# Masked minima and maxima that write scores to SBUF, exponentials in place there, and turned copies shared with VectorE

### What does this kernel compute?

```python
# block 0: attention with two causal softmaxes
attn = softmax(where(causal, A1, min)) - lam * softmax(where(causal, A2, min))
# block 0: feed-forward
quant_mask = argmax(einsum('bl,lxy->bxy', x @ m1, m2) + mb, -1)   # 8 blocks of 64
mid = relu(einsum('ai,aji->aj', x, w1p[j, quant_mask]))
# block 1: attention, 16 heads of 64
weights = softmax(where(tril, q @ k / 8, -1e9))
# block 1: each of two local layers, 8 heads of 64
q, k = l2norm(q) * q_scale, l2norm(k) * k_scale     # then rotated
# windows of 64 queries against the window before and their own, 128 keys
mask = (i < j) | (i > j + WINDOW) | (j == -1)
attn = softmax(where(mask, -max, 8 * q @ k))
```

### What was edited?

The masked minimum of the full attentions writes its output to `probs` in SBUF and not back into the bank, and the exponential works in place in `probs`; the next scores wait for the minimum. In the local layers the mask products and their bf16 tables are gone: a masked maximum per tile of 128 queries adds a table from SBUF, writes `probs`, and the exponential works in place. `probs` has 8 slots for 6. In block 1 VectorE copies the turned tile of the second head of each pair, ScalarE that of the first. The local layers' first window takes 128 keys, of which the table masks the later ones, and `v` itself as values, so that a fill of `vs` with zeros falls away. The argmax layer has two logit banks and two buffers of candidates, and GpSimd does one of its products. To make room, `w0` lies in the tile of the local layers' weights and `xpos` in that of the argmax layer's, so these loads wait for the end of that layer in both streams. All lists in `ORDER` are new.

```diff
-PROB_SLOTS, TURN_SLOTS = 6, 4
+PROB_SLOTS, TURN_SLOTS = 8, 4
 # loads
-            for part in ("masks", "ffn0", "layer1", "local"):
+            for part in ("masks", "ffn0", "layer1"):
                 issue(sp, part)
+            for st in streams:
+                sp.wait_ge(st.f_out.sem, st.f_out.at(1))
+            issue(sp, "local")
 # pe_scores
-                pe.wait_ge(st.exped.sem, st.exped.at(2 * cell, r))
+                pe.wait_ge(st.maxed.sem, st.maxed.at(2 * cell, r))
 # pe_local
-                        pe.wait_ge(st.exped.sem, st.exped.at(2 * i, r))
-                    for p in range(2):
+                        pe.wait_ge(st.maxed.sem, st.maxed.at(3 * i - 1, r))
+                    for g in range(2 * NT):
+                        k0 = max(HALF * (g - 1), 0)
                         for e in range(2):
                             half = slice(HALF * e, HALF * e + HALF)
-                            pe.matmul(st.bank(e)[HALF * p:HALF * p + HALF, :], identb[half, half], bands[half, P * p:P * p + N], start=True, stop=False)
...
+                                            st.k[half, i, k0:k0 + P], start=True, stop=True)
 # act_exp
-                ins = act.activation(st.probs[:, slot % PROB_SLOTS, at:at + n], st.bank(e)[:, at:at + n], ACT.Exp, bias=st.nm[:, col:col + 1], scale=-1.0,
+                part = st.probs[:, slot, at:at + n]
+                ins = act.activation(part, part, ACT.Exp, bias=st.nm[:, col:col + 1], scale=-1.0,
                                      accum_out=...)
 # act_attention (act_local likewise)
-                    for e in range(2):
-                        act_copy_turned(act, st, A, r, i - 1, e)
-                        yield
+                    act_copy_turned(act, st, A, r, i - 1, 0)
+                    yield
 # dve_max
+            slot = 2 * cell + e
+            if slot >= PROB_SLOTS:
+                if s:
+                    dve.wait_ge(st.joined.sem, st.joined.at(i - 1))
+                else:
+                    turns_in.wait_full(dve, st, "p", r, (slot - PROB_SLOTS) // (2 * A.parts), e)
...
-                ins = dve.tensor_tensor_reduce(out=part, in0=part, in1=causal[:, N - n:], ...)
+                ins = dve.tensor_tensor_reduce(out=st.probs[:, slot % PROB_SLOTS, at:at + n], in0=st.bank(e)[:, at:at + n], in1=causal[:, N - n:], ...)
 # dve_attention (dve_local likewise)
+                if 1 <= i <= CELLS:
+                    dve_copy_turned(dve, st, A, r, i - 1, 1)
+                    yield
 # dve_local
-                        ins = dve.tensor_reduce(st.peak[:, 4 * e:4 * e + 4], st.bank(e).rearrange("p (t n) -> p t n", n=P), AX.X, ALU.max, negate=True)
+                        for t in range(NT):
+                            ins = dve.tensor_tensor_reduce(out=st.probs[:, slot % PROB_SLOTS, t * P:(t + 1) * P], in0=st.bank(e)[:, t * P:(t + 1) * P],
+                                                           in1=bands[:, min(t, 1) * P:min(t, 1) * P + P], op0=ALU.add, op1=ALU.max, scale=1.0, scalar=-BIG,
+                                                           accum_out=st.peak[:, 4 * e + t:4 * e + t + 1])
 # argmax layer, TensorE
-                pe.matmul(st.bank(1), st.lrT[:, t * P:(t + 1) * P], m2[:, :], start=True, stop=True).then_inc(st.f_logit.sem, 1)
+                    pe.matmul(st.bank(1 + t % 2), st.lrT[:, t * P:(t + 1) * P], m2[:, :], start=True, stop=True).then_inc(st.f_logit.sem, 1)
```

More of the change, by code:

```diff
@@ L81, in host_tables @@
     band = np.where((c[None, :] >= a[:, None]) & (c[None, :] <= a[:, None] + WIN), 0.0, NEG).astype(f)
-    first = np.where(c[None, :] < HALF, NEG, band).astype(f)
+    first = np.where(c[None, :] <= a[:, None], 0.0, NEG).astype(f)
     quarters = (i[:, None] // 32 == np.arange(4)[None, :]).astype(f)
@@ L87, in host_tables @@
         "rope": rope, "xpos": xpos, "ident": np.eye(P, dtype=f),
-        "causal": causal, "bands": np.concatenate([first] + [band] * NT, 1), "quarters": quarters,
+        "causal": causal, "bands": np.concatenate([np.where(i[:, None] < HALF, first, band), band], 1), "quarters": quarters,
         "shift": np.concatenate([down, carry], 1), "rev": (FX - np.arange(FX)).astype(f)[None, :],
@@ L258, in adaln_kernel @@
         turns_in = Turns(ctx, nc, [ps[:, 6 + n, :] for n in range(2)])
-        ident, identb, shift = sb("ident", [P, P]), sb("identb", [P, P], BF16), sb("shift", [P, 2 * P])
+        ident, shift = sb("ident", [P, P]), sb("shift", [P, 2 * P])
         down, carry = shift[:, 0:P], shift[:, P:2 * P]
         causal = sb("causal", [P, N])
-        bands = sb("bands", [P, N + P], BF16)
+        bands = sb("bands", [P, 2 * P])
         cols = sb("cols", [P, a["cols"].shape[1]])
@@ L273, in adaln_kernel @@
         ones = sb("ones", [1, P])
-        w0 = sb("w0", [P, 6 * 256])
         wo0 = sb("wo0", [P, 2, D])
         lamd, neglam = sb("lamd", [P, 2, H0]), sb("neglam", [P, H0])
-        m1, m2 = sb("m1", [P, FL]), sb("m2", [FL + 1, FB * FX])
-        fw1, fw2 = sb("fw1", [P, FB * FX]), sb("fw2", [P, 4, D])
+        early = sb("early", [P, FL + 3 * FB * FX])
+        m1, m2 = early[:, 0:FL], early[0:FL + 1, FL:FL + FB * FX]
+        fw1 = early[:, FL + FB * FX:FL + 2 * FB * FX]
+        fw2 = early[:, FL + 2 * FB * FX:].rearrange("p (j n) -> p j n", n=D)
         cT, cE = sb("cT", [P, 2, B]), sb("cE", [P, 2, B])
@@ L281, in adaln_kernel @@
         w1qkv, w1out = sb("w1qkv", [P, 3 * H1 * DH1]), sb("w1out", [P, 8, D])
-        rope, xpos = sb("rope", [P, 2, NT, DH1]), sb("xpos", [P, 4, NT, DHW])
+        rope = sb("rope", [P, 2, NT, DH1])
+        xpos = early[:, 0:4 * NT * DHW].rearrange("p (w t d) -> p w t d", w=4, t=NT)
         turns = sb("turns", [P, DEPTH, 4, NT, DHW])
         wqkv, wow = sb("wqkv", [P, DEPTH, 3 * INNER]), sb("wow", [P, DEPTH, 4, D])
+        w0 = wqkv[:, 0, :]
         gw1, gw2 = sb("gw1", [P, DEPTH, 2 * HID]), sb("gw2", [P, DEPTH, NC, D])
@@ L309, in __init__ @@
                 self.ssn, self.rn, self.nw = (sb(n(w), [P, 64]) for w in ("ssn", "rn", "nw"))
-                self.mx = sb(n("mx"), [P, 2, FB])
+                self.mx = sb(n("mx"), [P, 4, FB])
                 self.prods = [self.turn[:, 2 * i:2 * i + 2, :] for i in range(2)]
@@ L317, in __init__ @@
                 self.lrT = self.k[0:FL + 1, 0, :]
-                self.eq, self.mask, self.hid0 = (self.probs[:, i, :] for i in range(3))
+                self.eq, self.hid0 = ([self.probs[:, 2 * n + t, :] for t in range(2)] for n in range(2))
                 self.aT = self.q
@@ L407, in adaln_kernel @@
             "layer0": [(w0[:, :], a["w0"]), (causal[:, :], a["causal"]), (lam, a["lam"].partition_broadcast(P))],
-            "masks": [(bandf, a["bands"]), (rows[:, :], a["rows"].partition_broadcast(P)), (wo0[:, :, :], a["wo0"])],
+            "masks": [(bands[:, :], a["bands"]), (rows[:, :], a["rows"].partition_broadcast(P)), (wo0[:, :, :], a["wo0"])],
             "ffn0": [(m1[:, :], a["m1"]), (m2[:, :], a["m2"]), (fw1[:, :], a["fw1"]), (fw2[:, :, :], a["fw2"])],
@@ L414, in adaln_kernel @@
         loaded = {part: ctx.enter_context(nc.semaphore("loaded_" + part)) for part in loads}
-        s_const, s_silu, s_modc, s_mod, s_gate, s_lam, s_masks, s_wo0, s_turns = (ctx.enter_context(nc.semaphore("s_" + w)) for w in (
-            "const", "silu", "modc", "mod", "gate", "lam", "masks", "wo0", "turns"))
+        s_const, s_silu, s_modc, s_mod, s_gate, s_lam, s_wo0, s_turns = (ctx.enter_context(nc.semaphore("s_" + w)) for w in (
+            "const", "silu", "modc", "mod", "gate", "lam", "wo0", "turns"))
         CONSTS = 6 + B
@@ L486, in pe_turn @@
             to = turns_in.take(pe, st, "p", r, i, e)
-            slot = (4 * i + e if A.parts == 2 else 2 * i + e) % PROB_SLOTS
+            slot = (2 * A.parts * i + e) % PROB_SLOTS
             for b, (_, _, at) in enumerate(A.blocks(i)):
@@ L569, in pe_local @@
                     if i:
-                        pe.wait_ge(st.exped.sem, st.exped.at(2 * i, r))
-                    for p in range(2):
+                        pe.wait_ge(st.maxed.sem, st.maxed.at(3 * i - 1, r))
+                    for g in range(2 * NT):
+                        k0 = max(HALF * (g - 1), 0)
                         for e in range(2):
                             half = slice(HALF * e, HALF * e + HALF)
-                            pe.matmul(st.bank(e)[HALF * p:HALF * p + HALF, :], identb[half, half], bands[half, P * p:P * p + N], start=True, stop=False)
-                    for g in range(2 * NT):
-                        k0, n = max(HALF * (g - 1), 0), HALF if g == 0 else P
-                        to = slice(g // 2 * P + P - n, g // 2 * P + P)
-                        for e in range(2):
-                            half = slice(HALF * e, HALF * e + HALF)
-                            ins = pe.matmul(st.bank(e)[HALF * (g % 2):HALF * (g % 2) + HALF, to], st.q[half, i, HALF * g:HALF * g + HALF],
```

(155 more changed lines are left out.)

22 lines of the change are left out of this document (3 added, 19 removed), and 102 rows, old and new, of the table ORDER.

### What does the profiler show before the change?

One profiled execution on the slowest core, in us unless ns is written; L12 is line 12 of the kernel. 1 busy time (PEld: TensorE's weight loads), 2 busy tenths in 40 slices (PEclk: granted clock), 3 DMA queues, 4 the chain that ended last, 5 costly groups with the idle time before them and its releaser, 6 DMA issues.

```text
span 765.1 us, 12863 instructions; the slowest of 8 cores (758.7 to 765.1 us)
## 1 busy us (share of the span) xinstructions
PE 615.2 (80%) x4572; PEld 394.1 (52%) x4572; DVE 437.9 (57%) x1300; ACT 413.8 (54%) x1184; POOL 162.2 (21%) x248
## 2 busy tenths in 40 slices
PE   4987888776768989999998888787679678968556
PEld 4444545454236546667555565544544466645444
DVE  2568787874886845545744449665329333662222
ACT  0568776661111378882577656476456666535521
POOL 1000001011002920003810004433206200440000
PEclk9999998996879999999999999989999797898886
DMA  8900000000000000000000000200200200020000
GB/s 233 310 3 1 2 1 2 1 2 0 0 1 1 0 1 2 1 1 1 1 1 1 2 1 1 50 1 1 50 1 1 50 1 1 1 49 1 15 1 14
DMA packets 6204, 15.42 MB, mean 20 GB/s; under 512 B 957, under 2 KB 3389, under 8 KB 5630
## 3 DMA queue, kind: packets, MB, share of 16 engines
q1 hardware_dynamic: 6142, 14.61, 6.7%
HBM read 10.41 MB, written 0.52 MB: 14 GB/s over the span
## 4 chain that ended last, share of the span: by engine, by line
PE 53%; DVE 23%; ACT 14%; issue 6%; DMA 1%; POOL 1%; SPq 1%; POOLq 0%; ACTq 0%; DVEq 0%
PE ps L476 9%; PE ps L634 6%; ACT s_probs L907 5%; PE ps L505 5%; PE ps L489 5%; PE ps L621 5%; DVE s_turn L1269 4%; ACT s_probs L848 4%; DVE ps L1139 3%; PE ps L681 2%; PE ps L644 2%; PE ps L797 2%; DVE s_probs L1182 2%; PE ps L785 2%; ACT s_turn L826 2%
## 5 line engine op out<-in xcount | busy, mean ns | idle before, releaser
L1139 DVE CUSTOM_DVE_ANT_0 ps<-ps,causal 128x384 f32<-128x384 f32 (+3 forms) x256 | 119.0, 520 | 78.4 <-PE ps L476 78.3
L848 ACT ACTIVATE s_probs<-ps,s_nm 128x384 f32<-128x384 f32 (+3 forms) x256 | 134.1, 541 | 37.1 <-DVE s_nm L1139 28.5
L826 ACT COPY s_turn<-ps 128x512 f32<-128x512 f32 (+1 forms) x176 | 90.0, 537 | 62.8 <-PE ps L489 35.7
L476 PE MATMUL ps<-s_k,s_q 64*128 64x512 f32 (+3 forms) x384 | 73.2, 485 | 21.4 <-ACT s_probs L848 19.6
L489 PE MATMUL ps<-ident,s_probs 128*128 128x128 f32 x480 | 75.0, 286 | 8.1 <-ACT s_turn L826 5.2
L489 PEld LDWEIGHTS ps<-ident,s_probs 128*128 128x128 f32 x480 | 52.4, 143 | 40.1 <-issue 33.5
L505 PE MATMUL ps<-s_turn,s_v 128*64 128x128 f32 (+1 forms) x960 | 69.9, 286 | 1.7 <-ACT s_turn L826 1.7
L1026 POOL COPY s_tmp<-s_inv 128x512 f32<-128x512 f32 x32 | 19.7, 615 | 234.6 <-DVE s_inv L1151 165.2
L505 PEld LDWEIGHTS ps<-s_turn,s_v 128*64 128x64 f32 (+1 forms) x960 | 51.4, 131 | 33.7 <-issue 17.7
L907 ACT ACTIVATE s_probs<-ps,s_nm,s_rn 128x128 f32<-128x128 f32 x128 | 57.0, 478 | 10.8 <-DVE s_nm L1236 10.7
L634 PE MATMUL ps<-wqkv,s_hT 128*128 128x512 f32 x96 | 53.9, 669 | 10.1 <-ACT s_hT L975 6.5
(11 more groups left out here) (165 smaller groups left out, 1069.7 us busy)
## 6 DMA issues: line engine op xcount, KB each, us to landing
s_vs<-s_v SPq DMA_DIRECT2D x4, 512.0 KB, 5.6
w1qkv<-in_w1qkv_dram SPq DMA_DIRECT2D x1, 1536.0 KB, 10.0
wqkv<-in_wqkv_dram SPq DMA_DIRECT2D x1, 1536.0 KB, 14.6
s_vs<-s_v SPq DMA_DIRECT2D x4, 384.0 KB, 3.8
s_vs<-in_wmod_dram SPq DMA_DIRECT2D x2, 384.0 KB, 4.9
w<-in_w_dram SPq DMA_DIRECT2D x1, 768.0 KB, 6.7
gw<-in_gw_dram SPq DMA_DIRECT2D x1, 682.0 KB, 18.1
s_x<-in_x_dram SPq DMA_DIRECT2D x2, 256.0 KB, 7.5
```

The lines of the kernel that those rows point to most:

```text
L476: ins = pe.matmul(st.bank(e)[:, at:at + n], q[rows_, qt * P:(qt + 1) * P], st.k[rows_, k, 0:n], start=True, stop=True)
L826: act.copy(st.turn[:, (2 * i + e) % TURN_SLOTS, 0:n], turns_in.bank(st, "p", r, i, e)[:, 0:n]).then_inc(turns_in.emptied(st, "p", r, i, e), 1)
L848: ins = act.activation(st.probs[:, slot % PROB_SLOTS, at:at + n], st.bank(e)[:, at:at + n], ACT.Exp, bias=st.nm[:, col:col + 1], scale=-1. ...
L1139: ins = dve.tensor_tensor_reduce(out=part, in0=part, in1=causal[:, N - n:], op0=ALU.add, op1=ALU.min, scale=1.0, scalar=BIG, accum_out=st. ...
```

### What were the times without the change?

| what | value |
| --- | --- |
| median of 3 runs | 769.75 us |
| the profiled execution's own time | 766.85 us |
| its span on the slowest core | 765.1 us |
| TensorE busy | 615.2 us, 80% |
| VectorE busy | 437.9 us, 57% |
| ScalarE busy | 413.8 us, 54% |
| GpSimd busy | 162.2 us, 21% |
| mean granted TensorE clock of that core | 0.915 |

### Did it help?

New time over old: 0.9329, so faster.

The changed kernel takes 718.26 us (median of 3 runs, 716.89 to 718.31) against 769.75 us: a ratio of 0.9329, 95% interval 0.9301 to 0.9356, 51.5 us less. The profiled execution has a span of 716.4 us, 48.7 us less than that of before.

A forecast was written before the change was run, and what follows sets the result against it. TensorE was taken to bound the kernel: 29 us of waits back, plus 7.5 us of mask products, less 7 us for queued copies, about 30 us, takes 769.75 to 740 us, 8 times in 10 between 716 and 765.

The forecast's parts named there:

- TensorE sets the time and the wait for exponentials is what can be had: TensorE bounds the kernel; its scores wait for exponentials 25.9 us in full attentions and 21.3 us in local layers.
- half of 57.3 us of waits would come back, 29 us: TensorE's waits for exponentials and the first feed-forward layer's hidden product, 57.3 us: half, 29 us, was taken as gain.
- the dropped mask products give 7.5 us: On TensorE, dropping the mask products was to save 7.5 us.
- 7 us go to turned copies which queue behind minima on VectorE: Turned copies moved to VectorE were to queue behind minima there, taking 7 us off the gain.
- VectorE gets 74 us more work: On VectorE, masked maxima and read-outs were to add about 40 us net, and 64 turned copies 34 us.
- the copies' leaving ScalarE is worth nothing by itself: ScalarE loses 64 turned copies, 34 us of work; the sum counted no gain for that.
- the strongest danger is VectorE as the new limit together with an order that suits it badly, 775 us: VectorE becomes the limit, TensorE waits for maxima, the new stream order suits it badly: 775 us; no separate chance given.

### Why was the prediction right, and where its sizes were off?

The main cause is that TensorE's scores no longer hang on ScalarE. In the kernel before, a bank of scores came free only when its exponential had run, and ScalarE ran those exponentials in one queue with all turned copies of both streams. The scores waited 47.2 us for exponentials (25.9 in the full attentions, 21.3 in the local layers); in the changed kernel they wait 11.7 us for minima and maxima. That is 35.5 us less, TensorE's idle time fell by 38.1 us, and idle time is most of the 48.7 us by which the span fell.

Two parts of the change do it together: the minimum frees the bank (the early release), and VectorE takes a part of the copies. They were undone in orders of the two streams made by one rule (each engine takes the step whose inputs are there first). By that rule the kernel before takes 848.65 us and the changed instructions take 727.88, 121 us less. With the early release alone undone it is 747.69 us, with the copies alone put back 750.29: either part keeps most of the gain. With both undone it is 842.59 us, so all but 6 us of the gain is gone, though the other parts of the change were still there. These 121 us are more than the 51.5 measured, because the old instructions in their own order take 769.75 us and lose 78 us by the rule. No run undid a part in the changed kernel's own order.

Point by point:

- That TensorE sets the time and the wait for exponentials is what can be had: right. TensorE is still 58% of the chain that ended last.
- That half of 57.3 us of waits would come back, 29 us: right in kind, too small. Those waits fell from 57.3 to 16.5 us, by 40.8 us, 71%, and the whole idle time by 38.1 us. This mis-sized term is 12 of the 22 us between 740 and 718. The half was a guess about how two streams share an engine, and no row had shown it. The runs bear the reason out, though: in the order made by the rule the same waits fell from 57.3 to 1.6 us and idle time only from 149.9 to 125.7 us, 43% of it, and with the scores waiting for exponentials again in that order, 31.9 us of such waits cost 14.5 us of idle time. How much comes back is decided by the order.
- That the dropped mask products give 7.5 us: near. TensorE's busy time fell by 10.6 us, and they are the largest piece of it that can be named; the mean granted clock rose too, from 0.915 to 0.924. They were not put back alone.
- That 7 us go to turned copies which queue behind minima on VectorE: too much. In the changed kernel TensorE waits 1.3 us for VectorE's copies, which is some 6 us more of the 22. With the streams abreast it waits 7.4 us for them (3.1, 2.5 and 1.8 at three kinds of products), so this size too hangs on the order.
- That VectorE gets 74 us more work: too much. It got 25.6 us. The masked maxima and read-outs took 28.0 and 10.5 us and not 60, and the minima of the full attentions became cheaper, from 119.0 to 113.0 us, and their read-outs from 36.3 to 21.2. One product of the argmax layer, 5.5 us, went to GpSimd, which the prediction left out. The 64 copies took 39.6 us, where 34 were said.
- That the copies' leaving ScalarE is worth nothing by itself: this was the blind spot. The sum had no term for it, only a debit. With lists kept as they were, putting them back cost 39 us, with lists made for it 22 us. The second loss is no wait: idle time was 4.9 us less, and the same matmuls were busy 27.2 us longer at a granted clock of 0.876 in place of 0.929.
- That the strongest danger is VectorE as the new limit together with an order that suits it badly, 775 us: the order is indeed decisive. In the changed kernel the scores wait only 11.7 us for VectorE, but one loss did come through it: with the early release alone in the kernel before, the minima waited 36.5 us for free slots of `probs`. The old instructions took 848.65 us in an order by rule and 769.75 us in their own; and each of the two main parts alone, put into the kernel before with its own order nearly kept, made it slower, to 786.53 us (early release) and 787.08 us (shared copies). A prediction from waits alone assumes that the order is made anew for the new waits. Here it was: all four lists changed, with the second stream 50.5 us behind. That stagger is not the main cause: with the streams abreast the changed kernel took 727.88 us, 10 us more than in its own order.

What stays open: how the 51.5 us divide among the parts can't be said by adding single runs, since the parts stand in for one another. The argmax layer put back to one tile at a time cost 21 us, but its lists were others as well. The mask products, the later loads, the fill of `vs` and the 8 slots of `probs` were not tried by themselves; that the slots matter is suggested by the early release in the kernel before, with 6 slots, where the minima waited 36.5 us for turning products.

### What carries over to other kernels?

Draw the ring that ends a wait before pricing the wait: here scores, minimum, exponential, next scores, with copies queued among the exponentials. An engine that is half idle over the span can still be the ring's slowest member, and what else stands in its queue can count there: 64 copies put back into ScalarE's, busy 54% of the span, cost 22 us even in an order made for them. Two changes that open the same ring are to be tried together and with the instruction order made anew for them; tried singly in the old order these two looked like losses, of 16 and 17 us. And a wait's length is not its worth: of the waits taken away here 43% showed in the idle time in one order and 93% in another.

### What did the runs show of the hardware?

The cost of putting the copies back, in an order made for it, came wholly through TensorE's busy time, and with it went the clock: idle time 120.8 against 125.7 us, busy time 627.6 against 600.4 us for the same 4508 matmuls, granted clock 0.876 against 0.929 over the span. A granted mean of 0.78 in a stretch is a mixture of the two levels, 1.2 and 2.4 GHz. The kernel with both parts undone was down to 0.842 over its span, and half of its loss was busy time, 663.1 us against 600.4. Even cores of one execution differ: with the copies back one core had 0.921 granted and took 730.4 us, another 0.871 and took 752.0 us. So a part of what looks like work is clock. What lowered it is not shown, since TensorE stood idle less in the slower kernel.

A minimum that writes its output to SBUF in place of PSUM is a little cheaper, and its read-out is cheaper by two fifths. Before and after, for 128 x 512:

```profile
L1139 DVE CUSTOM_DVE_ANT_0 ps<-ps,causal 128x512 f32<-128x512 f32 x64 | 43.0, 716 | 33.8 <-PE ps L476 33.8
L1139 DVE DVE_READ_ACCUMULATOR2_ANT s_nm<- 128x1 f32 x256 | 36.3, 142 | 0.0
...
L1143 DVE CUSTOM_DVE_ANT_0 s_probs<-ps,causal 128x512 f32<-128x512 f32 x64 | 41.7, 683 | 10.2 <-PE ps L481 10.0
L1143 DVE DVE_READ_ACCUMULATOR2_ANT s_nm<- 128x1 f32 x256 | 21.2, 83 | 0.0
```

The same showed in the kernel before with the early release alone (687 and 83 ns). An exponential of 128 x 512 that reads SBUF in place of PSUM is a little dearer, 717 against 695 ns. The Trainium skill's page "ScalarE: Activation LUTs", section "Step-by-step: what each stage is for", says that ScalarE is closer to PSUM and VectorE closer to SBUF; by that rule, the trace agrees in the sign of both main instructions, but the read-out after the exponential goes the other way, 189 ns with SBUF against 216 with PSUM, so that the two durations together come to 906 ns against 911. With 3 to 5% of the main instruction the choice is worth far less than the wait that it moves.
